# Stores of the projection's last two chunks issued in the attention stage's block

**Profile.** How to read it: one execution, slowest core, us unless ns; L and a number is a source line. 1 busy time by engine, 2 the same in 40 slices (tenths; PEclk the granted TensorE clock), 3 DMA queues, 4 the chain that set the end, 5 groups by cost and what they waited for, 6 DMA issues and landing times. The chain is left out here.

```text
span 1273.1 us, 24701 instructions
## 1 busy us (share of the span) xinstructions
PE 1169.2 (92%) x7272; PEld 651.6 (51%) x7272; DVE 961.4 (76%) x2402; ACT 688.8 (54%) x882; POOL 174.5 (14%) x322
## 2 busy tenths in 40 slices
PE   3995999999999998999998999999999699999998
PEld 3883444444434433434443444443442378888887
DVE  6874778889889887989987888988990355555553
ACT  2341346766666674666675567666668333333322
POOL 3101221111112101112111210210211311111100
PEclk9995559999999998999999899999999789999999
DMA  2899103204103201400410320140001101111100
GB/s 81 318 296 287 31 14 79 39 2 97 39 2 82 50 7 36 97 6 13 101 25 4 75 57 6 41 91 7 6 10 34 55 34 49 49 49 49 49 16 33
DMA packets 135801, 76.98 MB, mean 60 GB/s; under 512 B 91136, under 2 KB 114688, under 8 KB 135680
## 3 DMA queue, kind: packets, MB, share of 16 engines
q1 hardware_dynamic: 135680, 75.53, 22.4%
HBM read 45.62 MB, written 29.36 MB: 59 GB/s over the span
## 5 line engine op out<-in xcount | busy, mean ns | idle before, releaser
L593 ACT ACTIVATE probs<-score_ps 128x1024 f32<-128x1024 f32 (+3 forms) x640 | 537.8, 894 | 273.6 <-PE score_ps L696 272.7
L624 DVE TENSOR_REDUCE part_max<-ring 128x1 f32<-128x512 f32 x768 | 484.4, 684 | 52.3 <-PE ring L678 47.7
L678 PE MATMUL ring<-qk_sb 48*128 48x512 f32 (+3 forms) x1280 | 411.3, 458 | 44.3 <-PEq L115 13.3
L678 PEld LDWEIGHTS ring<-qk_sb 48*128 48x128 f32 x1280 | 191.6, 196 | 336.3 <-DVE part_max L624 189.5
L716 PE MATMUL out_ps<-probs,v_sb 128*32 128x512 f32 (+3 forms) x2560 | 307.7, 554 | 0.0
L621 DVE CUSTOM_DVE_ANT_0 unread<-ring,mask 128x384 bf16<-128x384 f32 (+3 forms) x512 | 226.1, 487 | 51.2 <-PE ring L678 48.9
L696 PE MATMUL score_ps<-qk_sb 50*128 50x512 f32 (+3 forms) x1280 | 220.3, 401 | 10.9 <-issue 6.7
L552 POOL TENSOR_SCALAR_AFFINE_SELECT probs<-probs 128x256 f32<-128x256 f32 x256 | 102.5, 406 | 729.1 <-ACT probs L593 726.4
L696 PEld LDWEIGHTS score_ps<-qk_sb 50*128 50x128 f32 x1280 | 118.9, 190 | 85.6 <-ACT probs L593 50.9
L935 ACT ACTIVATE silu<-g_ps 128x512 f32<-128x512 f32 x48 | 28.6, 595 | 115.3 <-PE u_ps L1070 115.3
L716 PEld LDWEIGHTS out_ps<-probs,v_sb 128*32 128x32 f32 x2560 | 51.0, 109 | 75.9 <-issue 65.4
(11 more groups left out here) (99 smaller groups left out, 1173.9 us busy)
## 6 DMA issues: line engine op xcount, KB each, us to landing
qk_sb<-qk_scratch SPq DMA_DIRECT2D x384, 64.0 KB, 2.3
qk_scratch<-qk_sb SPq DMA_DIRECT2D x32, 512.0 KB, 5.2
xt<-in_L_attn_x SPq DMA_DIRECT2D x8, 512.0 KB, 3.7
v_scratch<-v_sb SPq DMA_DIRECT2D x8, 512.0 KB, 5.8
v_sb<-v_scratch SPq DMA_DIRECT2D x32, 128.0 KB, 3.1
ctx_scratch<-ctx_out SPq DMA_DIRECT2D x32, 128.0 KB, 2.0
ctx_now<-ctx_scratch SPq DMA_DIRECT2D x8, 512.0 KB, 3.8
xr<-in_L_attn_x SPq DMA_DIRECT2D x8, 512.0 KB, 4.7
```

The source lines that it names most:

```text
L593: act.activation(probs[:, n % PRING, :, lo:CH], score_ps[pair][:, :, lo:CH], ACT.Exp, scale=SCALE).then_inc(probs_done, 1)
L624: read = dve.tensor_reduce(to, bank[:, here], AX.X, ALU.max)
L678: mm = pe.matmul(bank[:, e * n:(e + 1) * n], ops[b].q(h, ROWS, slice(q_at, q_at + P)), ops[b].k(h, ROWS, slice(x * CH, x * CH + n)), start ...
```

**Starting point.**

| what | before |
|---|---|
| median of three launches | 1278.0 us |
| profiled execution: own time | 1274.83 us |
| profiled execution: span | 1273.1 us |
| TensorE busy | 1169.2 us (92%) |
| VectorE busy | 961.4 us (76%) |
| ScalarE busy | 688.8 us (54%) |
| mean granted clock of TensorE | 0.943 |

**Reference program.**

```python
def _L0_attn_ref(x, W_exp, b_exp, W_comp, b_comp):
    qkv = jnp.einsum('bsd,de->bse', x, W_exp) + b_exp
    q, k, v = (split_heads(t) for t in jnp.split(qkv, 3, axis=-1))
    scores = jnp.einsum('bhqd,bhkd->bhqk', q, k) * jax.lax.rsqrt(jnp.float32(hd))
    mask = (jnp.arange(S)[:, None] >= jnp.arange(S)[None, :]).astype(jnp.float32)
    scores = scores * mask - 10000000000.0 * (1.0 - mask)
    attn = jax.nn.softmax(scores, axis=-1)
    ctx = jnp.einsum('bhqk,bhkd->bhqd', attn, v)
    ...
    return jnp.einsum('bsd,de->bse', ctx, W_comp) + b_comp

def _L0_ffn_ref(x, w_gate, w_up, w_down):
    wg, wu, wd = (w.astype(x.dtype) * SCALE for w in (w_gate, w_up, w_down))
    ...
    h = jax.nn.silu(gate) * up
    return jnp.einsum('bsh,dh->bsd', h, wd)

x = x + _L0_attn_ref(_layernorm(x), L0_attn_W_exp, L0_attn_b_exp, L0_attn_W_comp, L0_attn_b_comp)
x = x + _L0_ffn_ref(_layernorm(x), L0_ffn_w_gate, L0_ffn_w_up, L0_ffn_w_down)
```

**Patch.** The ten stores of chunks 6 and 7 leave the projection's block. A function `store_rest`, returned by `project`, issues them on SyncE in the attention's block, behind the loads of the weights and of the chunks 2 and 3 of the first unit, and ahead of the placing of the row maxima. The stores there have no waits of their own.

```diff
@@ project, SyncE @@
             for c in range(2):
                 store(QC + c, c)
                 unit0.load(sp, qk_scratch, v_scratch, 0, c)
-            store(QC + 2, 0)
-            store(QC + 3, 1)
@@ project, its end @@
+    def store_rest(sp):
+
+        for n in range(NCH - 2, NCH):
+            for m in range(QKT):
+                sp.dma_start(qk_scratch[:, m * P:(m + 1) * P, n * CH:(n + 1) * CH].rearrange("x p t -> p x t"),
+                             qk_now[n % 2][:, :, m, :].bitcast(F32)).then_inc(qk_stored[n % 2][m], 16)
+            sp.dma_start(v_scratch[n].rearrange("(g p) f -> p g f", p=P),
+                         vs[n % 2].rearrange("p g t f -> p g (t f)")).then_inc(v_stored[n % 2], 16)
+    return store_rest
@@ attend, SyncE @@
             sp.dma_start(w_int[2].rearrange("p (k f) -> p k f", k=KD), w_down.rearrange("(k p) f -> p k f", p=P)).then_inc(w_in[2], 16)
             for c in range(2, QC):
                 ops[0].load(sp, qk_scratch, v_scratch, 0, c)
+            store_rest(sp)
             for k, (unit, event) in enumerate(in_order(prologue)):
                 if event[0] == "max_rows":
                     place_max(0, event[1], k + 1)
```

More of the change, by code:

```diff
@@ L394, in attend @@
 def attend(nc, qk_scratch, v_scratch, qk_stored, v_stored, ctx_scratch, ctx_out, ctx_stored, w_gate, w_up, w_down,
-           weights, ops, consts, load_next):
+           weights, ops, consts, store_rest, load_next):
     with ExitStack() as ctx:
@@ L1121, in layer @@
             v_stored = [inner.enter_context(nc.semaphore(f"v_stored{b}")) for b in range(2)]
-            project(nc, x2d, w_exp, b_exp, qk_scratch, v_scratch, qk_stored, v_stored, units, consts)
+            store_rest = project(nc, x2d, w_exp, b_exp, qk_scratch, v_scratch, qk_stored, v_stored, units, consts)
             attend(nc, qk_scratch, v_scratch, qk_stored, v_stored, ctx_scratch, ctx_out, ctx_stored,
-                   w_gate, w_up, w_down, weights, units, consts, first.start)
+                   w_gate, w_up, w_down, weights, units, consts, store_rest, first.start)
         feed(nc, x2d, first, out2d, ctx_stored, weights, consts)
```

**Effect.** Faster: a run takes 0.91% less time than it did.

In runs that alternate on the same chip, the kernel with the change took 1269.22 us (median of 22, 1260.35 to 1282.85) and the kernel before 1280.31 us (median of 22, 1271.7 to 1289.92). The ratio is 0.9909, with a 95% interval of 0.9883 to 0.9935: faster by some 11 to 12 us. The profiled execution took 1266.11 us, its span is 1264.4 us (before: 1274.83 and 1273.1).

What follows compares the result with a forecast made beforehand. SyncE's issuing of ten stores was taken to hold the end of the projection's block; removing 11.9 us gave 1278.0 - 11.9 = 1266.1, and a possible faster clock, counted only slightly, made it 1265 us, range 1254 to 1270.

Steps and rivals of the forecast that it cites:

- a share for a faster clock: Attention's prologue: clock might stay up with the gap gone, up to some 10 us, a third likely, only slightly counted.
- The sum: Whole kernel: 1278.0 - 11.9 = 1266.1, from the first maxima matmul starting near 98.95, 11.9 us earlier.
- Weights and loads come no later in relation to the block's start: Start of attention's block: weights and loads are issued first, in the same order and distance to the block's start.
- the weights no longer queue behind 5 MB of stores: Start of attention's block: weights are issued ahead of the stores; no separate size was given.
- The room for the stores: Attention's prologue: stores take SyncE 12 us, row maxima placed from near 133.5, first score at 158.3: about 25 us of room.
- the forecast way to no gain, late row maxima: Prologue: stores beside it delay the row maxima past 170, time stays near 1278 to 1282; not faster: 0.10 within, 0.03 slower.
- The clock: Attention's prologue: clock, 0.50 there before, might stay up without the gap, worth up to some 10 us; chance a third.
- TensorE's waits for VectorE: Attention's prologue: TensorE then waits more for VectorE, busy 12.06 of 15 us, which may let the clock fall anyway.

**Why the prediction was right.**

The prediction was 1265 us, faster by over 0.5%; measured were 1269.2 us against 1280.3 us, a ratio of 0.9909, which is 1266.4 us on the 1278.0 us that the prediction started from. Of the 4.2 us between 1265 and 1269.2, 2.3 are the kernel before, which took 1280.3 us and not 1278.0, and 1.1 a share for a faster clock, which the prediction counted in beyond its sum of 1266.1.

**Main cause.** The projection's block ended only when SyncE had issued ten stores of 512 KB, 12 us in which TensorE and VectorE had nothing to do. With the stores behind the weights and loads of the next block, TensorE's first matmul there came 0.8 us behind the projection's last work instead of 12.5 us, and the first scores, counted from that work, came 59.71 us behind it instead of 71.91: 12.2 us. Of these 11.7 us are the earlier start and 0.5 us the clock, which fell only after TensorE had started. With five of the ten stores left at the block's end the first scores came 65.01 us behind that work. With all ten moved, but SyncE kept at the block's end for about 8 us by small loads that nothing uses, they came 71.08 us behind it: 7.6 us from the later start, 3.2 from two engines that happened to be in each other's way, and 0.6 from the clock, which had fallen before the start.

**The sum.** The prediction took 11.9 us off, from the rows of the issues, and put the first score at 158.3; it came at 158.42. A hit that close is part luck: the first matmul of the block came 0.6 us later than forecast (99.54 for 98.95), and the stretch from it to the first score was 0.5 us shorter, by the clock.

**"Weights and loads come no later in relation to the block's start"** was said in passing, and is half of the gain's condition. With the stores moved as well but issued ahead of the weights, the block ended as early, TensorE started as early, and then stood 11.34 us for weights that ScalarE could cast at 118.58 instead of 104.63; the first score came at 169.81 and the ratio was 1.0015. An issue taken off one wait returns at the next if it stays ahead of what the next one needs. That the weights no longer queue behind 5 MB of stores, which the prediction also named, is so (5.3 us from issue to landing instead of 8.0), but gave nothing by itself: TensorE did not wait for the first of them in either kernel.

The Trainium skill, "DMA: Bandwidth & Descriptors", section "Issuing engines are not separate DMA queues", calls the time that a sequencer takes to initiate a DMA usually small relative to the DMA itself. Here one store took about 1.2 us to issue (ten in 11.9 us) and landed 5.2 us after its issue (the median), and ten in a row stood on the path. Not all of the 1.2 us need be SyncE's own work: the DMA engines were busy meanwhile (a share of 1.00 from 98 to 111 before, of 1.02 and more from 120 to 130 after), and no run issued these stores one by one into idle queues.

**The room for the stores** was judged rightly. They took SyncE 11.9 us beside the prologue, the placing of the row maxima began at 129.91 (forecast near 133.5), 28.5 us ahead of the first score, and the DMA queues were empty from 140 on. So the forecast way to no gain, late row maxima, did not arise.

**The clock**, the possible second gain of up to 10 us, gave half a microsecond. The gap in TensorE's work shrank from 13.3 to 1.6 us, and the granted clock still fell from 1.00 to 0.50, from 2.4 to 1.2 GHz, near 102, as it did between 101 and 102 before; it rose again only behind the first scores, between 180 and 185 (before: between 190 and 195). The prediction gave a third to its staying up and named TensorE's waits for VectorE as what might let it fall. That reason is not borne out: with 102 matmuls added between those of the prologue, TensorE was busy 75.00 of 75.00 us, and the clock fell near 103 and stayed at 0.50. The Trainium skill, "TensorE: Matmul & The Clock Gate", Part 1, has the clock set by how busy TensorE has been recently; by the busy time that the profile shows, this trace does not agree. Why the clock falls here is open.

**The profiled pair** shows 8.7 us less, not 12: behind the first score the same instructions took 3.1 us more in the one execution that was profiled. Executions of one kernel differed by up to 22 us with their mean clock (0.925 to 0.948), so 3.1 us in a single pair says nothing of the change.

**What to carry to other kernels.**

When a block ends for all engines together, look at which engine comes last and whether anything behind the block needs what that engine is doing; issues of stores that nobody waits for soon can move into the next block. Move them behind the loads that the next block waits for: placed ahead of them they gave back 11 of the 12 us. Where whole times vary by 1 to 2% between executions, a landmark in the trace just behind the change, here the first score, tells about 1 us apart: the stretch from the block's first matmul to it, less the waits named above, was 58.88 and 58.93 us in the two kernels whose clock was still up at its start, and 59.37, 59.44 and 59.44 us in the three where it had fallen.

**What the runs showed of the hardware.**

An operation of VectorE on 16 elements a partition, two inputs in SBUF, took 0.17 or 0.18 us at the same place of the other five traces and 3.39 us when it met a subtraction of GpSimd on SBUF operands that had begun 0.05 us earlier and ended within 0.02 us of it. The Trainium skill, "SBUF — State Buffer", section "Who interferes with whom", says that a VectorE instruction with two SBUF inputs contends with a GpSimd instruction that reads SBUF, and that the first to issue keeps the other out until it is done; the trace agrees. VectorE's reductions from PSUM, which ran beside the same subtraction in the kernel after (107.71 to 111.15), were not lengthened: four of them took 2.48 us there, as elsewhere.

What an issue costs SyncE depends on more than its size. Sixteen loads of 4 KB took 0.39 us each to issue; transfers of 4 KB that place row maxima took about 0.65 us each later in the kernel after (four in 2.59 us, from 224.94), but 1.0 us each right behind the ten stores (four in 4.05 us, from 129.91). Two sets of twelve loads of 64 KB, those of chunks 2 and 3, in that kernel:

```profile
101.52 5.93 SPq L104 DMA_DIRECT2D qk_sb<-qk_scratch  x12
...
108.09 9.22 SPq L104 DMA_DIRECT2D qk_sb<-qk_scratch  x12
```

Of the 9.22 us the first load alone took 3.97, the other eleven some 0.5 each (in the kernel before the first took 6.55 of 12.03 us), while the DMA engines were at a share above 1 by the profile. So issues of one shape differed by a factor of eight, and a price read beside busy queues need not hold beside idle ones. What held the long ones was not tried.
